# First self-attention of a two-layer decoder: scores once in four row groups, masked and reduced by VectorE, then transposed

### Which function is being tuned?

```python
def _L0_attn_ref(x, w_attn, b_attn, w_proj, b_proj):
    qkv = x @ w_attn + b_attn
    q, k, v = jnp.split(qkv, 3, axis=-1)
    q = q.reshape(B, T, H, D).transpose(0, 2, 1, 3)
    ...
    att = jnp.einsum('bhqd,bhkd->bhqk', q, k) * (1.0 / jnp.sqrt(jnp.float32(D)))
    causal = jnp.tril(jnp.ones((T, T), dtype=bool))
    att = jnp.where(causal[None, None], att, jnp.float32(-jnp.inf))
    att = jax.nn.softmax(att, axis=-1)
    y = jnp.einsum('bhqk,bhkd->bhqd', att, v)
    y = y.transpose(0, 2, 1, 3).reshape(B, T, C)
    return y @ w_proj + b_proj
...
x = _layernorm(x + _L0_attn_ref(x, L0_attn_w_attn, L0_attn_b_attn, L0_attn_w_proj, L0_attn_b_proj), axis=-1)
```

### What was edited?

The first self-attention takes the second one's form. Scores are computed once per quad (four heads in four row groups, four banks, without the upper right quarter); VectorE adds the mask and takes the minimum of the negated scores in one instruction, ScalarE takes the exponential with that minimum as its bias, TensorE transposes the probabilities (six 128x128 tiles per two heads) and ScalarE copies them out. Queries for odd and even heads are masked by GpSimd instead of ScalarE; keys and values leave PSUM through VectorE. All projections and transposes share one bank. The first batch's part of x is loaded first, the rest of x and the second mask after the weights, the output projection's weight and bias in the next lot. The context transposes wait for the last residual sum, no longer for the norm behind it.

```diff
-W_ATTN = {"L0_attn_w_attn": 0, "L0_attn_w_proj": 0, "L0_xattn_Wq": 1, "L0_xattn_Wk": 1, "L0_xattn_Wv": 1,
+W_ATTN = {"L0_attn_w_attn": 0, "L0_attn_w_proj": 1, "L0_xattn_Wq": 1, "L0_xattn_Wk": 1, "L0_xattn_Wv": 1,
...
-            sp.dma_start(causal_f, t["const"][:, C_CAUSAL1:C_COLS]).then_inc(const_loaded, 16)
-            sp.dma_start(x_res[:], t["x"].rearrange("(i p) d -> p i d", p=128)).then_inc(x_loaded, 16)
+            sp.dma_start(x_res[:, 0:2], x_rows[:, 0:2]).then_inc(x_loaded, 16)
...
             attention_weights(0)
+            sp.dma_start(x_res[:, 2:TILES], x_rows[:, 2:TILES]).then_inc(rest_loaded[1], 16)
+            sp.dma_start(causal_f, t["const"][:, C_CAUSAL1:C_COLS]).then_inc(rest_loaded[0], 16)
...
+            def scores(k):
+
+                b, c, m = k // 4, k // 2 % 2, k % 2
+                if k % 4 == 0:
+                    pe.wait_ge(F["k_ready"], b + 1)
+                    pe.wait_ge(F["q_ready"], 2 * b + 2)
+                if k:
+                    pe.wait_ge(F["max_ready"], 4 * k)
                 for i in range(2):
-                    for r in range(2):
...
-                    for r in range(2):
-                        last = mm(bank[EARLY_BANK + r][:, i * 256:i * 256 + 128], ident_b[:], causal_b[:], start=False, stop=True)
+                    for g in range(4):
+                        rows = slice(32 * g, 32 * g + 32)
+                        last = mm(bank[WIDE_BANK + g][:, i * 256:i * 256 + (i + 1) * 128],
+                                  f_q[b % 2][rows, m, c, i * 128:(i + 1) * 128],
+                                  f_k[b % 2][rows, c, 0:(i + 1) * 128], start=True, stop=True)
                 last.then_inc(F["s_psum"], 1)
...
+            def probabilities_T(k, half):
+                pe.wait_ge(F["p_ready"], 2 * k + half + 1)
+                if k or half:
+                    pe.wait_ge(F["pT_ready"], 2 * k + half)
+                for a in range(2):
+                    for n in range(3):
+                        last = tr(bank[TALL_BANK + a][:, n * 128:(n + 1) * 128],
+                                  f_probs[k % 2][2 * half + a][:, n * 128:(n + 1) * 128], ident)
+                last.then_inc(F["pT_psum"], 1)
...
+            scores(0)
+            for k in range(NQUADS + 2):
+                b, j = k // 4, k % 4
+                if k + 1 < NQUADS:
+                    scores(k + 1)
+                if 1 <= k <= NQUADS:
+                    probabilities_T(k - 1, 1)
+                if k == 0:
+                    pe.wait_ge(F["xT_ready"], 2)
+                turn_begins(k)
+                if b + 1 < BATCH and j == 0:
+                    queries(b + 1)
...
+                if 1 <= k <= NQUADS:
+                    outputs(k - 1)
+                if k < NQUADS:
+                    probabilities_T(k, 0)
+                if k >= 2:
+                    outputs_back(k - 2)
+                if j == 2 and 1 <= b < BATCH:
+                    heads_T(b - 1, k - 1)
+                if j == 3 and 1 <= b < BATCH:
+                    project(b - 1, k - 1)
...
-            pe.wait_ge(F["x_ready"], 3)
+            pe.wait_ge(F["y_ready"], BATCH)
...
+            def exponential(k, g):
+                act.wait_ge(F["max_ready"], 4 * k + g + 1)
+                for i in range(2):
+                    last = A(f_probs[k % 2][g][:, i * 128:i * 256 + 128], f_probs[k % 2][g][:, i * 128:i * 256 + 128],
+                             ACT.Exp, bias=f_max[:, k % 2, g, i:i + 1], scale=-1.0)
+                if g % 2:
+                    last.then_inc(F["p_ready"], 1)
...
+            for k in range(NQUADS + 1):
+                b, j = k // 4, k % 4
+                if k < NQUADS:
+                    exponential(k, 0)
+                if j == 3 and 1 <= b:
+                    heads_out(b - 1)
+                if k < NQUADS:
+                    exponential(k, 1)
+                if k >= 1:
+                    tall_out(k - 1, 1)
...
+                if k < NQUADS:
+                    exponential(k, 2)
+                    exponential(k, 3)
+                    tall_out(k, 0)
+                if k >= 1:
+                    sums_out(k - 1)
...
+            def maxima(k, g):
...
                 for i in range(2):
...
+                    last = V.tensor_tensor_reduce(f_probs[k % 2][g][:, i * 128:i * 256 + 128],
+                                                  bank[WIDE_BANK + g][:, i * 256:i * 256 + (i + 1) * 128],
+                                                  f_mask[:, 128 - i * 128:256], 1.0, 3e38, ALU.add, ALU.min,
+                                                  f_max[:, k % 2, g, i:i + 1])
                 last.then_inc(F["max_ready"], 1)
...
+                pool.wait_ge(F["q_copied"], b + 1)
+                for m in range(2):
+                    P.tensor_scalar(f_q[b % 2][:, m], f_qf, parity[:, m:m + 1], None, ALU.mult).then_inc(F["q_ready"], 1)
```

More of the change, by code:

```diff
@@ L525, in row_transposes @@
             def row_transposes(b):
[L526 to L529, removed]
+                if b == 1:
+                    pe.wait_ge(rest_loaded[1], 16)
                 for kc in range(CHUNKS):
                     for i in range(2):
-                        last = tr(bank[EVEN_BANK][:, kc * 256 + i * 128:kc * 256 + (i + 1) * 128],
+                        last = tr(bank[FREE_BANK][:, kc * 256 + i * 128:kc * 256 + (i + 1) * 128],
@@ L563, in maxima_T @@
[L563 to L581, removed]
-                for t in range(2):
[L583 to L602, removed]
-                last.then_inc(F["pv_psum"], 1)
@@ L605, in outputs_back @@
[L605 to L608, removed]
+                tokens_out(bank[FREE_BANK], f_xT, W, 2 * DIM).then_inc(F["v_psum"], 1)
+            def scores(k):
[5 more added lines that the diff above has]
+                    pe.wait_ge(F["max_ready"], 4 * k)
+                for i in range(2):
+                    for g in range(4):
[3 more added lines that the diff above has]
+                                  f_k[b % 2][rows, c, 0:(i + 1) * 128], start=True, stop=True)
+                last.then_inc(F["s_psum"], 1)
@@ new lines, in probabilities_T, with outputs @@
+            def probabilities_T(k, half):
[7 more added lines that the diff above has]
+                last.then_inc(F["pT_psum"], 1)
+            def outputs(k):
+                b, c, m = k // 4, k // 2 % 2, k % 2
+                if k % 4 == 0:
+                    pe.wait_ge(F["v_ready"], b + 1)
+                if k:
+                    pe.wait_ge(F["ot_ready"], k)
+                pe.wait_ge(F["pT_ready"], 2 * k + 2)
+                for t in range(2):
+                    for g in range(4):
+                        last = mm(bank[SUM_BANK][32 * g:32 * g + 32, t * 128:256], f_v[b % 2][:, t, c * 8 + 2 * g + m, :],
+                                  f_probsT[k % 2][:, g, t * 256:256 + t * 128], start=t == 0, stop=t == 1)
+                last.then_inc(F["pv_psum"], 1)
@@ new lines, in turn_begins, with outputs_back @@
+            def turn_begins(k):
+                b, j = k // 4, k % 4
+                if k >= 3:
+                    pe.wait_ge(F["o_ready"], k - 2)
+                if j == 0 and b >= 2:
+                    pe.wait_ge(F["y_ready"], b - 1)
+                if j == 3 and b >= 1:
+                    pe.wait_ge(F["oT_ready"], b)
+            def outputs_back(k):
+                pe.wait_ge(F["ot_ready"], k + 1)
+                b, j = (k + 2) // 4, (k + 2) % 4
+                if b + 1 < BATCH and j < 3:
+                    pe.wait_ge(F[("q_copied", "k_ready", "v_ready")[j]], b + 2)
+                elif b + 2 < BATCH and j == 3:
+                    pe.wait_ge(F["xT_ready"], b + 3)
@@ L609, in outputs_back @@
                 for i in range(2):
-                    last = tr(bank[OUT_BANK][:, i * 128:(i + 1) * 128],
-                              f_oT4[quad % 2][:, i * 128:(i + 1) * 128], ident)
+                    last = tr(bank[FREE_BANK][:, i * 128:(i + 1) * 128], f_oT4[k % 2][:, i * 128:(i + 1) * 128], ident)
                 last.then_inc(F["back_psum"], 1)
[L614 to L618, removed]
@@ L620, in project, with heads_T @@
-            def project(b):
-                pe.wait_ge(F["oT_ready"], b + 1)
[L622 to L625, removed]
-                tokens_out(bank[EVEN_BANK], f_oT, w_in["L0_attn_w_proj"], 0).then_inc(F["proj_psum"], 1)
+            def heads_T(b, done):
+                pe.wait_ge(F["o_ready"], done)
+                transposes(bank[FREE_BANK], f_tok[b % 2]).then_inc(F["oT_psum"], 1)
@@ L628, in _, with project @@
+            def project(b, done):
+                if b == 0:
+                    pe.wait_ge(w_loaded[1], LOADS[1])
+                pe.wait_ge(F["oT_ready"], b + 1)
+                pe.wait_ge(F["o_ready"], done)
+                tokens_out(bank[FREE_BANK], f_oT, w_in["L0_attn_w_proj"], 0).then_inc(F["proj_psum"], 1)
             row_transposes(0)
+            pe.wait_ge(w_loaded[0], LOADS[0])
+            queries(0)
```

(139 more changed lines are left out.)

196 lines of the change are left out of this document (54 added, 142 removed).

### Where does the old version spend its time?

One profiled execution on the slowest core, in us unless ns is written; L12 is line 12 of the kernel. 1 busy time (PEld: TensorE's weight loads), 2 busy tenths in 40 slices (PEclk: granted clock), 3 DMA queues, 4 the chain that ended last, 5 costly groups with the idle time before them and its releaser, 6 DMA issues.

```text
span 1148.1 us, 17664 instructions
## 1 busy us (share of the span) xinstructions
PE 848.5 (74%) x5091; PEld 569.3 (50%) x5093; DVE 584.2 (51%) x1868; ACT 426.0 (37%) x1022; POOL 112.6 (10%) x120
## 2 busy tenths in 40 slices
PE   3899997676759499993268886498876733999960
PEld 2556654444548477772245554344443421666640
DVE  2233354445372266664865776866577640322228
ACT  2133433442221244441058874386495611111100
POOL 0000000110017100003600000000000014000013
PEclk9599999987589799997669999676698856999985
DMA  9920002700003656553300000540000002111012
GB/s 309 352 93 1 1 1 102 338 0 1 0 15 107 200 183 183 184 184 109 100 1 1 1 1 1 232 208 0 0 0 0 2 14 91 42 46 46 32 44 90
DMA packets 65396, 95.14 MB, mean 83 GB/s; under 512 B 7616, under 2 KB 59200, under 8 KB 63808
## 3 DMA queue, kind: packets, MB, share of 16 engines
q1 hardware_dynamic: 60736, 81.89, 20.8%
q0 software_dynamic: 4608, 12.59, 3.4%
HBM read 55.66 MB, written 38.80 MB: 82 GB/s over the span
## 4 chain that ended last, share of the span: by engine, by line
PE 57%; DVE 17%; ACT 9%; issue 9%; POOL 5%; DMA 3%; SPq 0%; DVEq 0%; ACTq 0%; POOLq 0%
PE psum L790 11%; PE psum L806 8%; PE psum L496 4%; POOL sorted_x L2148 4%; ACT expert_in L1389 3%; PE psum L1001 3%; PE psum L585 3%; PE psum L557 3%; PE psum L916 3%; PE psum L780 3%; PE psum L488 3%; PE psum L797 2%; PE psum L928 2%; DVE y_acc L1818 1%; PE psum L480 1%
## 5 line engine op out<-in xcount | busy, mean ns | idle before, releaser
L790 PE MATMUL psum<-expert_in,work 128*128 x576 | 149.4, 389 | 1.4 <-issue 1.1
L806 PE MATMUL psum<-expert_out,work 128*128 x384 | 105.9, 388 | 0.9 <-DVE work L1798 0.7
L790 PEld LDWEIGHTS psum<-expert_in,work 128*128 128x128 f32 x576 | 86.9, 195 | 38.6 <-issue 37.8
L1293 ACT ACTIVATE work<-psum 128x256 f32<-128x256 f32 x120 | 46.2, 385 | 150.1 <-PE psum L780 150.0
L780 PE MATMUL psum<-const,work 128*128 128x128 f32 x240 | 48.2, 285 | 48.0 <-DMA work<-sorted_x 37.0
L1600 DVE TENSOR_REDUCE expert_in<-psum 128x2 f32<-128x256 f32 x64 | 32.8, 554 | 89.1 <-PE psum L560 89.0
L2159 POOL DMA_INDIRECT work<-sorted_y,pos x48 | 46.1, 960 | 315.9 <-DMA sorted_y<-work 301.9
L1783 DVE TENSOR_TENSOR work<-work,psum 128x512 f32<-128x512 f32 x24 | 16.5, 688 | 113.9 <-ACT work L1300 113.9
L1464 ACT ACTIVATE work<-psum,work 128x256 f32<-128x256 f32 x128 | 71.0, 562 | 8.2 <-DVE work L1989 7.5
L1300 ACT ACTIVATE work<-psum 128x64 f32<-128x64 f32 (+1 forms) x120 | 35.9, 299 | 88.2 <-PE psum L790 83.8
L806 PEld LDWEIGHTS psum<-expert_out,work 128*128 128x128 f32 x384 | 63.7, 191 | 7.5 <-issue 2.0
(11 more groups left out here) (244 smaller groups left out, 1603.3 us busy)
## 6 DMA issues: line engine op xcount, KB each, us to landing
expert_in<-in_expert_in SPq DMA_DIRECT2D x8, 2048.0 KB, 14.6
sorted_x<-zeros SPq DMA_DIRECT2D x15, 1024.0 KB, 10.7
work<-sorted_x SPq DMA_DIRECT2D x120, 128.0 KB, 2.1
sorted_y<-work SPq DMA_DIRECT2D x120, 128.0 KB, 1.8
expert_out<-in_expert_out SPq DMA_DIRECT2D x4, 2048.0 KB, 28.4
x_res<-in_x SPq DMA_DIRECT2D x1, 1024.0 KB, 7.5
w_region<-in_L_attn_w_attn SPq DMA_DIRECT2D x1, 768.0 KB, 7.9
sorted_x<-x_res,pos POOLq DMA_INDIRECT x48, 2.4
```

Of the source, the lines that this page charges most:

```text
L790: last = mm(dst, xgT[a][:, kc, :], w, start=kc == 0, stop=kc == 1)
L806: last = mm(bank[moe.y_banks[a]][:, 0:DIM], hidT[a][:, n * 128:(n + 1) * 128], w_d[:, bass.ds(e_d, 1), n, :], start=n == 0, stop=n == n_k - 1)
L1293: A(xgT[u % 2].rearrange("p c n -> p (c n)"), bank[u % 2][:, 0:DIM], ACT.Copy)\
```

### How long did it take before?

| | |
|---|---|
| time, median of 3 runs | 1160.87 us (1159.39 to 1168.75) |
| profiled execution, its own time | 1150.0 us |
| its span | 1148.1 us |
| busy in the span: PE, DVE, ACT, POOL | 74%, 51%, 37%, 10% |
| first scores of the first self-attention | at 27.4 us |
| first matmul after it (context transposes) | at 191.7 us |
| PE busy in 50 to 110 us | 60.0 of 60 us |
| granted clock in 20 to 30, 30 to 50, 50 to 70, 70 to 160 us | 1.00, 0.53, 0.79, 1.00 |
| granted clock in the second self-attention, 600 to 680 us | 1.00 |

### Faster or slower?

The kernel now needs 4.8% less time.

The changed kernel takes 1093.09 us (median of 4 runs, 1089.59 to 1100.36), the kernel before 1160.57 us beside it: a ratio on record of 0.9524, 95% interval 0.9465 to 0.9584. So the gain in whole time is known only to about 10 us, and the traces have to show where it lies. The profiled execution has a span of 1088.6 us against 1148.1 us, 59.5 us less. Five moments in the two traces divide that difference. A quad is counted where ScalarE copies its output out of PSUM.

A forecast was written before the change was run, and what follows sets the result against it. The prediction took TensorE to bound the old quads and ScalarE's summed work the new ones. Gains of 30 us (pace), 4 (front) and 2 (tail), less 5 (filling), made about 31 us: 1130 us, range 1112 to 1147.

The forecast's parts named there:

- TensorE sets the pace: First self-attention before the change: TensorE never rests in 60 to 170 us, while VectorE and ScalarE wait for scores.
- The pace: First self-attention: a quad takes 6.6 us instead of 8.5; sixteen quads times 1.9 us make 30 us gained.
- TensorE fits under that: Changed first self-attention, per quad: TensorE (about 6 us) and VectorE (about 5) fit under the 6.6 us expected from ScalarE's sum.
- The filling: Start of the first self-attention: a ring that fills more slowly costs 5 us.
- as it is: Start of the first self-attention: the low clock, 0.53 in 30 to 50 us, is left unchanged in the forecast.
- The front: Ahead of the first scores: they start at 23 us instead of 27.4, from load order and serial projections; 4 us gained.
- The tail: End of the first self-attention: the context projection no longer waits for the last norm; 2 us gained.
- The way in which it could have ended slower: First self-attention: single free bank and alternating engine waits stretch the quad to 9.5 us, about 1177 us; chance slower 0.03.

### Why was the prediction wrong?

The forecast had the direction, and a gain of 31 us where the profiled execution gained 59.5 and the medians 67. The main cause of the gain was in its first sentence, that TensorE sets the pace. In the old form TensorE all but never rested (69.93 busy of 70.10 us for eight quads), and the change took 28.7 us of its work out of those eight quads (41.25 us busy), after which they took 48.54 us instead of 70.15. With the mask matmuls alone left out, the old kernel's first self-attention ended 46.2 us earlier; with the early score pass alone left out, 42.5 us earlier, at a clock of 0.80 and not 1.00 in its steady part. Which of the two weighs more is therefore not shown. They cannot be added either, since half of the mask matmuls are in the early pass and with either gone other waits appear (the changed kernel's whole gain there is 58.9 us). That four heads' scores run side by side, and that work moved between ScalarE, VectorE and GpSimd, was not tried by itself.

Of the 59.5 us, the four terms of the forecast's sum had these sizes:

1. **The pace: 30 us forecast, 35.5 measured.** The forecast took 8.5 us a quad before and 6.6 after; from the first to the last quad's output it was 8.2 and 5.8. The 6.6 came from ScalarE's instructions summed one by one to 5.8 us a quad, then raised by the 0.8 us by which a quad of the second self-attention exceeds the same sum. But successive ScalarE instructions overlap: over eight quads of the changed kernel their own times add up to 49.1 us, and its busy time is 39.39, 4.9 a quad. That 5.8 came so near the measured pace is luck. And ScalarE was not what sets the pace: 4.5 us more work on it made eight quads 0.9 us longer, while 5.2 us more on TensorE made them 4.3 us longer. The step "TensorE fits under that" had the two engines the wrong way round, and the trace of before spoke against it: ScalarE was not nearly full in the second self-attention. It was busy there for 32.68 of 40 us, less than TensorE (33.98), and its copies waited 15.9 us for TensorE's transposes. The windows view of 600 to 640 us and the lines view of 600 to 690 us:

```profile
600.00:640.00 40.00, 33.98 (x314) 23.99 (x315) 25.47 (x116) 32.68 (x66) 0.00 (x0) 1.00 0.01 1
```

```profile
L1398 ACT ACTIVATE expert_in<-psum 128x1024 f32<-128x1024 f32 x24 | 24.6, 1024 | 17.2 <-PE psum L1001 15.9
```

2. **The filling: a loss of 5 us forecast, a gain of 18.3 measured.** This is the step that failed, and with 23 us it is most of the miss. From the first scores to the first quad's output, the old form took 35.1 us and the new one 16.8. The forecast left the low clock of the start "as it is" and took 5 us off for a ring that fills more slowly. It didn't ask what the old form had to finish before its first output: the early pass of a whole chunk with a wait for VectorE behind each unit, the transposes of the maxima, the shift, and only then late scores. With the early pass left out, the first quad's output came 25.0 us sooner. And the clock was no constant of the start: with four early waits in the old form filled with extra matmuls, TensorE held 1.00 where it had been at 0.50 from 32 to 58 us, and the first output came 7.7 us sooner, net of an earlier start. The new form was at 0.50 for about 6 us only, from 22.5 to 29 us, and with its score matmuls run twice it was never at 0.50 there.

3. **The front, from the start to the first scores: 4 us forecast, 7.6 measured.** The last load waited for did land 4.2 us sooner (8.8 instead of 12.9 us). With the old load order put back alone, the first scores started 6.1 us later and everything behind them as much: 4.3 from the load, and 1.8 from a projection whose eight matmuls took 3.79 us instead of 2.01. That pace is not a result of the load order as far as the traces show. With two copies a quad added on ScalarE, all of them behind the first scores, and the new load order kept, the load landed at 7.7 us, but three projections took 3.79, 3.79 and 3.63 us and the first scores came at 22.2 us instead of 19.8, 5.2 us ahead of the old kernel. So about 4 us are the loads; the rest is pace that differs from trace to trace, and the shorter preparation, which was not tried by itself. The size of this miss is in part luck.

4. **The tail: a gain of 2 us forecast, a loss of 2.5 measured.** This rested on a misreading of the diff, which the text on the change shares. The old context transposes waited for the third batch's norm, not for the last one; they followed the last projection at once. The new wait is for the last residual sum, which is later, and the profile shows TensorE waiting 0.93 us for it. Another 0.9 us or so goes to parts of an earlier batch's norm that VectorE now has between the last two quads, and 0.5 us to transposes at half clock. That split is read from the trace of the changed kernel and wasn't tried by itself.

The way in which it could have ended slower, alternating waits on the one shared bank, exists in small: TensorE is idle for 15% of the steady turns, 7.4 us of eight quads, of which 2.7 us are waits for VectorE to empty the shared bank and 4.4 us waits for ScalarE's copies. It did not come near to eating the gain.

The Trainium skill, in "TensorE: Matmul & The Clock Gate", section "Part 3: Packing small matmuls — row/col tiling", says that several small matmuls, each in its own strip of the array, run concurrently. The trace agrees: the sixteen matmul instructions that give the scores of four heads, in four row groups, took 0.94 us after the change. Before, with two heads in two row groups at a time, four heads took two units of 1.05 us each (0.42 and 0.63), 2.1 us in all, in either pass.

### What carries over to other kernels?

Where one engine is busy all the time, count what each of its small helper instructions costs in time, not in arithmetic: 128 mask additions of 128x128 in bf16 cost 19.7 us per eight quads, while the same additions folded into the instruction with which VectorE took its maxima anyway left VectorE's busy time at 31 us. Price the way to the first output as a term of its own: list what has to be finished before it in either form, and take a low clock there as something that the change may remove. When the new form is forecast by an engine's sum, use busy time over a stretch, since instruction means add up to too much, and ask which engine's extra microsecond would come out at the end.

### What was unexpected in the hardware?

The clock was low in stretches in which TensorE was busy all the time. In the kernel before it was at 0.50 from 44 to 58 us, with TensorE busy for every microsecond:

```profile
44.00:48.00 4.00, 4.00 (x17) 2.66 (x17) 1.02 (x2) 0.81 (x1) 0.00 (x0) 0.50 1.04 341
48.00:52.00 4.00, 4.00 (x15) 2.23 (x14) 0.00 (x0) 1.88 (x4) 0.00 (x0) 0.50 1.04 345
```

What it ran there were score matmuls in two row groups with bf16 masks between them, and two projections of eight full-size matmuls each, at 46.3 and 54.9 us. Behind the first of the two the clock stayed at 0.50, and it rose at the end of the second. With one score pass in the old form TensorE was busy for all of 28 to 40 us at 1.00, then waited for ScalarE once:

```profile
41.64 0.70 PE L585 MATMUL psum<-expert_in 32*128 32x256 f32 x4 [0.77 <-ACT expert_in L1191]
```

The clock was at 0.50 from about 43 us to 63, though TensorE was busy for 17.0 of the 18 us from 44 to 62. In other traces waits did not bring the clock down: with the scores of the changed kernel run twice it stayed at 1.00 through a wait of 2.4 us behind the first scores. With full-size matmuls put into the waits of the old form's start the fall never came either. Whether it is the kind of matmul that counts was not tried by itself, and each of these is one trace. The Trainium skill, in "TensorE: Matmul & The Clock Gate", section "What's actually happening", says: "the default state is throttled, and activity releases the throttle." The start of the changed kernel agrees, where the clock was back at about 29 us, behind eight full-size matmuls; the 12 busy microseconds at 0.50 in the kernel before do not.

The recorded clock doesn't tell everything about the first matmuls. With the granted clock recorded as 1.00, the first eight matmuls of a projection behind idle time took 3.72 us in the changed kernel (0.47 us each) and the next eight 2.01 us (0.25 each). With the old load order sixteen of them took 3.79 us per eight, and with more work on ScalarE, added only behind them, all twenty-four were slow (3.79, 3.79 and 3.63 us).
